# Reordered end, queries at the border, an early fourth part of the last stage, and first loads by quarters in a cross-attention and recurrence kernel

## The diff under test

It has these parts:

- First loads by quarters: context 0 on SP and `Wk` on ScalarE's queue come in four parts each, and the first keys are made contraction by contraction in four open banks. The parameters of layer 1 go to SP, behind two ring pieces.
- Group 0: its MLP does without the queries. All four first FC tiles are split at 336 columns. The queries of group 1 are made in `border(0)` between the column transposes.
- The order LAST changes from 2, 0, 1, 3 to 0, 2, 1, 3: group 0 is first. Its statistics go into VectorE's recurrence in the last MLP, its norm and columns into ScalarE's and TensorE's part of that MLP, and its mixes behind the group norm, before the gate.
- Group 3's projections: only one set of statistics and the second set's columns and mixes remain here; two of four `g` tiles go before the columns. The last recurrence no longer has `last_mixes(1)` at step 2.
- Last recurrence: the second `last_out` and the third `last_mixes` come one step earlier, the third set's FK tiles all at step 14. GpSimd takes the third set's statistics in four instructions instead of twelve. Its additions stay where they were.
- The end: a Sqrt of one column before the group norm's, with two sigmoids before and two behind; the last gate piece by piece, with `Wo` following by contraction; norm and columns of the last set interleaved.

```diff
 
-LAST = [2, 0, 1, 3]
+
...
-         12: [("ln", 2)], 14: [("fk", 2, 0), ("fk", 2, 1)], 15: [("fk", 2, 2), ("fk", 2, 3)],
+         13: [("ln", 2)], 14: [("fk", 2, at) for at in range(4)],
...
         def last_rows(k, b):
 
-
-            return x1_b[b] if LAST[k] == 0 else X[:, GB * (LAST[k] == NG - 1) + b, :]
+            return x1_b[b] if LAST[k] < 2 else X[:, GB * (LAST[k] == NG - 1) + b, :]
...
@@ -495,6 +498,9 @@
             def mlp(g):
                 n = g * GB + GB - 1
                 weigh(n, E - 1)
+                if g == 0:
+                    mlp_first()
+                    return
...
+            def mlp_first():
+
+
+                n, w, cut = GB - 1, weights(0, ("fc", 0)), (GB - 1) * LQ
+                for b in range(GB - 1):
+                    evacuated(pe, ("TY", b))
+                first = [wide() for e in range(E)]
+
+                def columns(e, lo, hi):
+                    return product(bank[first[e]][:, lo:hi], [(w[:, c, e * P:(e + 1) * P], YT[:, c, lo:hi])
+                                                              for c in range(E)])
+
+                columns(0, 0, cut)
+                evacuated(pe, ("RD", n))
+                k = opened(SC[0])
+                closed(out_proj(k), ("WC", n), k)
+                for e in range(1, E):
+                    columns(e, 0, cut)
+                k = opened(SC[1])
+                pe.wait_ge(xn_ready["ln2"], n + 1)
+                rows_to_cols(k, xn[:, 1, :], ("TY", n))
+                evacuated(pe, ("TY", n))
+                for e in range(E):
+                    closed(columns(e, cut, T), ("FC", 0, e), first[e])
+                mlp_rest(0, E)
+
+            def mlp_rest(g, made):
                 for m in range(4):
                     channels_out([("FC", g, 4 * m + e) for e in range(E)], weights(g, ("fc", m)), YT,
-                                 lo=1 if m == 0 else 0)
+                                 lo=made if m == 0 else 0)
                     piece_done(g, ("fc", m))
                     w = weights(g, ("pj", m))
                     if m < 3:
@@ -546,6 +581,8 @@
                         piece_over[PIECES.index((g, ("pj", m)))] = (mlp_used, g * 3 + m + 1)
                     else:
                         piece_done(g, ("pj", m))
+                    if g == NG - 1 and m == 0:
+                        last_cols(0)
...
             def recurrence_out(g, w, b):
                 k = opened((SC[0], SC[1], WIDE[0], WIDE[3])[b]) if g < NG else wide()
-                closed(product(bank[k][0:LQ, :], [(C[0][:, c, b * LQ:(b + 1) * LQ], w[:, c, :]) for c in range(E)]),
-                       ("WO", g - 1, b), k)
+                for c in range(E):
+                    if g == NG and b == 0:
+                        pe.wait_ge(og_ready, NG + c)
+                    last_ = product(bank[k][0:LQ, :], [(C[0][:, c_, b * LQ:(b + 1) * LQ], w[:, c_, :])
+                                                       for c_ in range(E)], c, c + 1)
+                closed(last_, ("WO", g - 1, b), k)
 
             def border(g):
                 if g == 0:
+                    pre_cols(g, 0)
                     for b in range(GB):
-                        pre_cols(g, b)
+                        evacuated(pe, ("TX", GB + b))
+                    query(1, 0)
+                    pre_cols(g, 1)
+                    pre_cols(g, 2)
+                    query(1, 1)
+                    pre_cols(g, 3)
+                    query(1, 2)
+                    query(1, 3)
                     return
...
-                if g == NG - 1:
-                    last_cols(0)
                 if g != NG - 2:
-                    w, late = weights(g, PRE_P[3]), g < NG - 1
+                    w, names = weights(g, PRE_P[3]), [("P", g, 4, e) for e in range(E)]
                     pe.wait_ge(mix_ready, g * MIXES + MIXED[4])
-                    channels_out([("P", g, 4, e) for e in range(E)], w, mixed[4], any_bank, hi=E - late)
-                    if not late:
+                    if g < NG - 1:
+                        channels_out(names, w, mixed[4], any_bank, hi=E - 1)
+                    else:
+                        channels_out(names, w, mixed[4], any_bank, hi=2)
+                        last_cols(1)
+                        channels_out(names, w, mixed[4], any_bank, lo=2)
                         piece_done(g, PRE_P[3])
-                if g == NG - 1:
-                    last_cols(1)
...
-            pe.wait_ge(ctx_in[0], 16)
-            pe.wait_ge(wk_in, 16)
-            for e in range(E):
-                k = narrow()
-                closed(keys(k, 0, e), ("K", 0, e), k)
+
+            k0 = [opened(SC[e]) for e in range(E)]
+            for c in range(E):
+                pe.wait_ge(ctx0_in[c], 16)
+                pe.wait_ge(wk_in[c], 16)
+                for e in range(E):
+                    last_ = product(bank[k0[e]][:, 0:LK], [(Wk[:, c_, e * P:(e + 1) * P], ctx_t[:, 0, c_, :])
+                                                           for c_ in range(E)], c, c + 1)
+                    if c == E - 1:
+                        closed(last_, ("K", 0, e), k0[e])
...
-            load_ctx(0)
-            sp.dma_start(Wk[:, :, :], wk.rearrange("(c p) n -> p c n", p=P)).then_inc(wk_in, 16)
+            for c in range(E):
+                sp.dma_start(ctx_t[:, 0, c, :], ctxT[0, c * P:(c + 1) * P, :]).then_inc(ctx0_in[c], 16)
...
+            sp.dma_start(mw1[:, :, :], maa_w1.rearrange("(c p) n -> p c n", p=P)).then_inc(params_in, 16)
...
+            sp.dma_start(ucol[:, :], u).then_inc(params_in, 16)
...
-                    if g > 0:
+                    if g == NG - 1:
+                        blocks_after(p, IN_STEPS, IN_STEPS + UNITS)
+                        last_std(0)
+                        blocks_after(p, IN_STEPS + UNITS, RS * UNITS)
+                    elif g > 0:
                         blocks_after(p, IN_STEPS, RS * UNITS)
...
+            for c in range(E):
+                act.dma_start(Wk[:, c, :], wk[c * P:(c + 1) * P, :]).then_inc(wk_in[c], 16)
             act.dma_start(colt[:, :], cols).then_inc(cols_in, 16)
             act.dma_start(Wq[:, :, :], wq.rearrange("(c p) n -> p c n", p=P)).then_inc(wq_in, 16)
...
-            act.dma_start(ucol[:, :], u).then_inc(params_in, 16)
+            act.dma_start(cb[:, :], cproj_b.partition_broadcast(LQ)).then_inc(wc_in, 16)
+            act.dma_start(Wc[:, :, :], wc.rearrange("(c p) n -> p c n", p=P)).then_inc(wc_in, 16)
...
-                if g + 1 < NG:
+                if 0 < g < NG - 1:
                     for e in range(E):
                         query(g + 1, e)
-                else:
+                elif g == NG - 1:
                     late_gate(NG - 2, E - 1)
...
+                        if g == NG - 1 and m == 0:
+                            last_norm(0, e, e + 1)
+                            if e == E - 1:
+                                last_cols(0)
...
             def pre_cols(g):
                 for b in range(GB):
+                    if g == 0 and b in (1, 3):
+                        query(1, b // 2)
                     cols_out(("LN", "pre", g, b), lambda e: XA[:, e, b, 1:LQ + 1], "r_ln1_w", "r_ln1_b")
-
-            def last_norm(k):
-                for b in range(GB):
+                if g == 0:
+                    query(1, 2)
+                    query(1, 3)
...
                 if g == NG - 1:
-                    last_norm(0)
-                    last_cols(0)
+                    last_norm(1)
                 for e in range(0 if g == NG - 2 else E - (g < NG - 1)):
+                    if g == NG - 1 and e == 2:
+                        last_cols(1)
                     name = ("P", g, 4, e)
                     ready(act, name)
                     nc.scalar.activation(GT[:, e, :], tile(name)[:, 0:T], ACT.Silu).then_inc(freed(name), 1)
-                if g == NG - 1:
-                    last_norm(1)
-                    last_cols(1)
...
+                        if i == 12:
+                            last_norm(2)
                         elif i == 13:
-                            last_norm(2)
-                        elif i == 14:
                             last_cols(2)
                     last_keys(2)
-                    last_gate(2)
+                    last_gate(2, 0, 2)
+                    nc.scalar.activation(ahead[:, :], epsc[:, :], ACT.Sqrt)
                     group_std(p)
-                    last_norm(NG - 1)
-                    last_cols(NG - 1)
+                    last_gate(2, 2)
+                    for b in range(GB):
+                        last_norm(NG - 1, b, b + 1)
+                        if b > 0:
+                            last_cols(NG - 1, b - 1, b)
+                    last_cols(NG - 1, GB - 1, GB)
                     last_keys(NG - 1)
...
@@ -1546,8 +1635,12 @@
                 for e in range(E):
                     own.step(nc.vector.tensor_scalar(C[0][:, e, :], C[0][:, e, :], col("gn_w", e), col("gn_b", e),
```

(29 more changed lines are left out.)

67 lines of the change are left out of this document (43 added, 24 removed).

## The computation

```
# layer 0: cross attention and MLP
h  = x + softmax((ln1(x) Wq + bq) (ctx Wk + bk)^T / sqrt(32), 16 heads) (ctx Wv + bv) Wc + bc
x0 = h + gelu(ln2(h) FC + fb) PJ + pb                       # 512 -> 2048 -> 512
# layer 1: a recurrence over the 112 rows
xa = ln(x0);  sx = xa shifted by one row - xa
five mixes of xa and sx by low-rank products (W1, then W2)  -> k, w, v, r, g
k, v, r = mixes times 512 x 512;  g = silu(mix Wg);  w = exp(-exp(decay + tanh(mix td1) td2))
s = k v + w s;  out = r (u k v + s)          # 32 heads, states of 16 x 16, row after row
x1 = x0 + (groupnorm(out) * g) Wo
xc = ln(x1);  mixes xk, xr of xc and its shift
y  = x1 + sigmoid(xr Wfr) * (relu(xk Wfk)^2 Wfv)
```

## Where the time went without the edit

| | us |
|---|---|
| median of 3 runs | 1736.65 (1735.44 to 1737.56) |
| profiled execution, its own time | 1739.64 |
| its span | 1736.7 |
| TensorE busy | 1621.9 (93%) |
| VectorE busy | 1178.6 (68%) |
| ScalarE busy | 666.3 (38%) |
| GpSimd busy | 281.0 (16%) |
| mean granted clock of TensorE | 0.973 |

### Profiler output for the unedited kernel

One profiled execution on the slowest core, in us unless ns is written; L12 is line 12 of the kernel. 1 busy time (PEld: TensorE's weight loads), 2 busy tenths in 40 slices (PEclk: granted clock), 3 DMA queues, 4 the chain that ended last, 5 costly groups with the idle time before them and its releaser, 6 DMA issues.

```text
span 1736.7 us, 21228 instructions
## 1 busy us (share of the span) xinstructions
PE 1621.9 (93%) x7976; PEld 870.2 (50%) x7976; DVE 1178.6 (68%) x1850; ACT 666.3 (38%) x1551; POOL 281.0 (16%) x377
## 2 busy tenths in 40 slices
PE   6999999799999999999999999999899998987968
PEld 3555555445555454555555555555445454433423
DVE  1232200366998895669997955799899677999741
ACT  2456511225666223246662222466431226222111
POOL 1100000122211001231210011221100142036020
PEclk9999999899999999999999999999999998999989
DMA  8011112143111223351112333510132342222221
GB/s 273 3 30 37 36 49 94 56 123 108 47 38 61 76 74 132 110 153 39 46 32 83 97 126 101 162 46 9 48 100 86 119 139 88 79 93 78 69 91 45
DMA packets 76787, 142.24 MB, mean 82 GB/s; under 512 B 16672, under 2 KB 26784, under 8 KB 76688
## 3 DMA queue, kind: packets, MB, share of 16 engines
q1 hardware_dynamic: 61664, 105.51, 19.1%
q0 software_dynamic: 11776, 31.70, 6.2%
q10 hardware_dynamic: 3248, 3.70, 0.7%
HBM read 117.03 MB, written 23.86 MB: 81 GB/s over the span
## 4 chain that ended last, share of the span: by engine, by line
PE 69%; DVE 21%; issue 5%; ACT 3%; ACTq 1%; DMA 1%; POOL 0%; SPq 0%; DVEq 0%; POOLq 0%
PE bank L344 40%; PE bank L678 8%; PE bank L532 6%; DVE C L1426 5%; PE bank L386 4%; PE bank L378 3%; PE bank L538 2%; PE bank L398 2%; DVE C L1435 2%; DVE YB L1444 2%; DVE sm L1363 1%; DVE C L1596 1%; DVE C L1418 1%; PE bank L644 1%; PE bank L629 1%
## 5 line engine op out<-in xcount | busy, mean ns | idle before, releaser
L1426 DVE TENSOR_TENSOR_SCAN C<-XA,C 128x896 f32<-128x896 f32 x112 | 228.8, 2043 | 4.2 <-ACT XA L1108 1.0
L1363 DVE CUSTOM_DVE_ANT_0 sm<-bank,maskb 112x375 f32<-112x375 f32 x256 | 124.4, 543 | 139.4 <-PE bank L378 139.0
L344 PE MATMUL bank<-ctx_t,Wk 128*128 128x375 f32 x512 | 198.4, 513 | 12.7 <-DMA Wk<-in_wk 11.3
L344 PE MATMUL bank<-SX,ring 128*128 128x448 f32 (+2 forms) x544 | 195.9, 519 | 4.1 <-issue 4.1
L344 PE MATMUL bank<-Wv,ctx_t 128*125 128x512 f32 x384 | 180.9, 596 | 0.4 <-ACT C L1074 0.4
L386 PEld LDWEIGHTS bank<-ident,sm 112*125 112x125 f32 x768 | 124.6, 191 | 105.6 <-ACT sm L1089 45.0
L1095 ACT ACTIVATE probT<-bank 125x336 f32<-125x336 f32 x256 | 114.1, 446 | 160.5 <-PE bank L386 159.1
L1089 ACT ACTIVATE sm<-sm,nm 112x375 f32<-112x375 f32 x256 | 153.3, 599 | 3.3 <-DVE nm L1363 3.3
L344 PEld LDWEIGHTS bank<-SX,ring 128*128 128x128 f32 x544 | 100.5, 190 | 95.5 <-issue 92.5
L532 PE MATMUL bank<-HT,ring 128*128 128x448 f32 x384 | 146.3, 539 | 0.0
L386 PE MATMUL bank<-ident,sm 112*125 112x112 f32 x768 | 125.9, 273 | 8.7 <-ACT probT L1095 8.7
(11 more groups left out here) (185 smaller groups left out, 2408.4 us busy)
## 6 DMA issues: line engine op xcount, KB each, us to landing
ring<-in_stream SPq DMA_DIRECT2D x64, 1024.0 KB, 5.3
ctx_t<-in_ctxT SPq DMA_DIRECT2D x16, 750.0 KB, 4.7
rkw_scratch<-HT POOLq DMA_DIRECT2D x32, 224.0 KB, 5.0
...
```

Source lines behind the costliest of these rows:

```text
L344: last_ = nc.tensor.matmul(out_ap, pairs[k][0], pairs[k][1], start=(k == 0), stop=(k == len(pairs) - 1))
L1363: nc.vector.tensor_tensor_reduce(out=sm[0:LQ, slot, :], in0=tile(name)[0:LQ, 0:LK], in1=maskb[:, n % 2, :], scale=-SCALE, scalar=3.0e38, o ...
L1426: own.step(nc.vector.tensor_tensor_scan(out=part, data0=wrep[:, i % 2, :], data1=part, initial=0.0, op0=ALU.mult, op1=ALU.add))
```

## Timing with the edit

The edit saved 1.1% of the run time.

The changed kernel takes 1718.09 us (median of 4 runs, 1716.10 to 1719.59) against 1736.77 for the kernel before beside it: a ratio of 0.9893 (0.9875 to 0.9910). A second series of the same kernel gave 1715.45 (4 runs, ratio 0.9873, 0.9853 to 0.9894). The mean of the two series, 1716.8, is what the experiments are compared with. The change wins 19 to 21 us. The prediction said 1709, with 1701 to 1720.

The account below looks back on a forecast made before the run. TensorE held 69% of the chain of waits, VectorE 21%. The terms sum to −27.4 us; from the profiled 1739.64, 3.0 above the median of 1736.65, the median should be 1709.3, stated as 1709, range 1701 to 1720.

Parts of the forecast that it names:

- Start, −8.4: First loads and keys: weight quarters land from 4.4 us, keys end at 17.0 instead of 25.86; 8.4 us saved.
- MLP of group 0, −10.1: Group 0's MLP without the queries, three more FC tiles split: 19.3 us against 29.45; 10.1 us saved.
- border, +3.7: Group 0's border: queries fill TensorE's hole but stand in line with transposes; W1 ends at 349.5 instead of 345.83, 3.7 us lost.
- the rival of half clock: Group 0's border: clock falls with queries in place too, up to three queries and W1 slower; +11 us, 1720; chance 10%.
- Last MLP, +3.2: Group 3's MLP: four `bn_stats` pairs between VectorE's steps and 16 TensorE transposes add 3.2 us; mixes free in the wait for y.
- Group 3's projections, +2.7: End of group 3's projections: second set's columns behind a table load and two Silu, near 1447.9 instead of 1445.20; 2.7 us lost.
- Last recurrence, −7.3: Last recurrence: second set's mixes leave VectorE's line, last step ends at 1619.1 instead of 1620.42; 7.3 us saved.
- The rival that TensorE sets it: Last recurrence gets no shorter if TensorE sets its steps or the first mixes do not fit; 7.3 us lost, 1716; chance 13%.
- Group norm to gate, −3.7: Behind the last recurrence: last sum and square root earlier, y early enough, gate starts near 1650.1 instead of 1655.15; 3.7 us saved.
- Gate and `Wo`, −4.7: Last gate and `Wo`: each gate piece releases its products, full clock, 16.7 us instead of 21.4; 4.7 us saved.
- Norm and columns, −2.8: End, behind the last norm: 16 column activations, 5.45 us, shrink to eight, 2.7 us; 2.8 us saved.
- The slower rival, ScalarE's line,: Last MLP: copies of decays wait in ScalarE's line behind norm and columns; 33 us more, 1742; chance 4%.

## Looking back

### Why the prediction was right, and where it was not

The direction, the range and most of the mechanism held: start, MLP, recurrence, and gate with `Wo` are right within 0.7 us, and VectorE waits 2.09 for y where the prediction said about 2. But 1709 is 8 to 9 us too low, and the change is worth two thirds to three quarters of what was forecast. Between the spans of the two profiles 6.3 of the 27.4 are missing (5.5 between their own times); the other 2 to 3 come from the offset. The sum was taken from an execution 3.0 above its median, and that offset was subtracted from the result as if the changed kernel's would be the same. The changed kernel's profiled execution, 1717.74, stands at its median. What lifted the first one was in part half clock in group 0's attention (3.2 us between the profiles), and that is no property of the kernel.

By its steps:

- *Start, −8.4; measured −7.7.* The landing of the quarters, the 5.1 us at 0.63 a record and the end at 17.0 were right (17.28). "So its table is in" was wrong: the load stands behind the wait for the first tile. The run with the table first gives 0.84 us back.
- *MLP of group 0, −10.1, and border, +3.7; measured −9.4 and +4.7.* Together 4.7 instead of 6.4; the run without this part is slower by 4.7 in the profile. In the MLP the sum let the first FC tile start without a wait; TensorE waits 1.62 there, by the row for VectorE. The four quarters of 112 columns give half of it back (3.83 for 4.56). In the border the rival of half clock came, for one query: 4.88 us for 3.19. The prediction had set against it that the clock "was still full until 330, and from there TensorE is busy"; but the 3.35 us of idle time stand ahead of the query as they stood ahead of the transposes. This is the 1.0 that the term lacks (W1, 4.04 for 4.3, gives a little back). The rival's price of 11 did not come: from 314 on the clock reads 1.00 again, and W1 ran at full clock. In the kernel before, where TensorE had 2.0 us of work from 333 to 336 and none from 336 to 339, it read 0.50 all that time. So the queries do bring the clock back before W1, as the run without them confirms; they don't keep it.
- *Last MLP, +3.2; measured +2.3 until the second pair of products, +1.4 until W1.* Both engines move, but TensorE ends last (`Wo` starts without a wait), and its share is 16 transposes (1.70, and 0.49 of waiting). VectorE's 3.2 are swallowed by the wait for y. The mixes were free, as forecast.
- *Group 3's projections, +2.7; measured +4.9, and +3.3 in the second series.* From the first norm to the last column it is 10.6 instead of 8.3, +2.3, which is the term. Of the rest 1.6 is clock, by the two series: the first projection ran at half clock in the first (5.96 us, 3.25 in the second). The last 1.0 is in both. TensorE stands idle inside the second low-rank products, where it did not before, and nothing in the profile says what for. All twelve profiles of kernels with the change at this place have such a gap, of 0.44 to 1.22 us, and seven of them half clock in the projection behind it; the kernel before has neither. The cause stays open. The table load has no drain of 1.38 behind it, as the Trainium skill ("ScalarE: Activation LUTs", section "What ACT_TABLE_LOAD costs") would have it: the norms end at 1430.63, the Silu starts at 1431.94, 1.31 later, so the row was the right choice. What the step overlooked is larger: VectorE stands idle 15.6 us there (13.2 before), and 11.2 us could be had by scanning first.
- *Last recurrence, −7.3; measured −7.3.* The rival that TensorE sets it was wrong at this length. It begins to hold when VectorE comes 12 us sooner: with the mixes behind the scans, 2.3 of 12.2 us did not get through.
- *Group norm to gate, −3.7; measured −0.4. This is the step that failed.* It let the last sum take 3.17 at full clock behind a gap of its own making (1.8 lost), put its end 0.5 too early, and held that "y comes early enough". y was out for 8.7 us instead of 3.5, and the gate waited 0.9 for it. The 1 MB load that goes out when FR is done was issued at 1640.73 in the kernel before, and y's write followed at 1646.01, 5.3 us later, when the load was as good as through. With the change the load is 15.4 us sooner and y, thanks to its own earlier root, 19.6: it follows 1.1 us behind the load and runs beside it. With y moved ahead of the load, 0.7 of the 0.9 went into the wait beside GpSimd's addition instead.
- *Gate and `Wo`, −4.7; measured −5.4.* By the run without them the pieces are worth 3 us of waiting for sure. The clock was partly luck: `Wo` took 14.57 in this profile and 15.56 in that of the second series.
- *Norm and columns, −2.8; measured −1.4.* The eight columns were sized rightly. But the first columns wait on ScalarE for transposes that stand behind all of `Wo`, and hold up the third norm: 0.7 by the run with that norm ahead. 0.4 is the FK products, 14.87 where they took 14.43.
- *The slower rival, ScalarE's line,* did not come: VectorE waits 1.0 us in all for copies of decays in 112 scans.
